# GpSimd's inverse roots in six operations instead of seven, in a graph network of four layers

## The chip, the cores and the metric

The kernel runs on one core of a Trainium2 chip. The metric is the device time of one execution in microseconds (us), the median of several runs. In the profile the engines are PE (TensorE's matmuls), PEld (its weight loads), DVE (VectorE), ACT (ScalarE), POOL (GpSimd) and SP (which issues most transfers).

## The reference

There are 6250 nodes with 128 features each, and 100000 edges. Four residual blocks run one after the other, each on the features after a layer norm and a ReLU: a three-layer graph network with batch-norm constants, one gated layer with an attention over the edges and a batch norm over all nodes, a five-step gated network between an encoder and a decoder, and one last sum over neighbours with a linear layer.

```python
def _layernorm(x, axis=-1, eps=1e-05):
    m = jnp.mean(x, axis=axis, keepdims=True)
    v = jnp.var(x, axis=axis, keepdims=True)
    return (x - m) / jnp.sqrt(v + eps)
...
h = jnp.maximum(_layernorm(x, axis=-1), 0.0)
x = x + _L0_gnn_ref(h, ...)     # h = relu(bn(relu(bn((h + sum over edges of h) @ W1)) @ W2)), 3 times
h = jnp.maximum(_layernorm(x, axis=-1), 0.0)
x = x + _L1_gnn_ref(h, ...)     # attention, GRU, batch norm over the nodes: rsqrt(var + eps)
h = jnp.maximum(_layernorm(x, axis=-1), 0.0)
x = x + _L2_gnn_ref(h, ...)     # encoder, 5 x (sum over edges, GRU), decoder, sigmoid
h = jnp.maximum(_layernorm(x, axis=-1), 0.0)
x = x + _L3_gnn_ref(h, ...)     # (sum over edges of h) @ W.T + b
```

The inverse roots that the change touches are the 1/sqrt(v + eps) of the second, third and fourth layer norm, and the one of the batch norm.

## The kernel before, in words

A sum over the edges is a matrix product with a matrix of edge counts (49 blocks of 128 nodes each way) that the kernel builds once and then reads again for each layer, as bytes. A step g of the main loop takes one block of 128 nodes as stationary operand and a stretch (a third) of the targets: 19, 16 or 14 blocks of columns. The features are split into a high and a low part, so that a step has eight or ten matmuls at L2188: for each bank of PSUM one with `hi` and one with `lo`. Per step DVE cuts the high part (`high`, L2540) and widens its share of the count bytes (`wide`, L2035), ACT copies the high part (`hi`, L2402) and widens the rest, and POOL subtracts to make the low part (`lo`, L2127). PE waits for `hi`, `lo` and ACT's `wide` of step g before the step's first matmul. There are three buffers of each, so these engines can be up to three steps ahead of PE.

The dense work of the layers is spread over the same loop, in pieces ("chunks") of one or two blocks, 25 per layer. A chunk has a fixed step at which each engine does its part (tables CHAIN, LEAVE and ENTER give the distances), and every engine works through its own list in order. POOL has, beside `lo`, these pieces:

- leaving the first network (semaphores `lv_...`): at step g, ahead of `lo` of step g, an inverse root for the chunk's two variances (from DVE's L2641), then three more operations (L2118 to L2120). ACT uses the result three steps later (L2482);
- entering the gated steps: the batch norm's root once (`bn`, then L2099 to L2102, which ACT's L2450 waits for), and for each of 25 chunks an inverse root (from L2598) and L2110, which DVE's L2586 waits for. Some of these chunks come before step 0 of that loop;
- the decoder (`decode`): right behind `lo` of step g an inverse root (from DVE's L2619) and L2137 to L2139, which ACT's L2504 waits for; behind them `lo` of step g + 1.

`inverse_root(y, t, m, var)` is called 76 times: y = (var + eps)^(-0.5) by a power, and then the factor t = 1.5 - 0.5 (var + eps) y^2 of one Newton step, which the caller multiplies into y. Its operands are 128x2 (or 128x1) numbers.

Of the kernel before, what the change touches and what calls it, by code (L numbers as in the profile page):

```python
# [18 lines left out]
ALU = mybir.AluOpType  # L19
# [14 lines left out]
LN_EPS = 1e-5  # L34
# [1834 lines left out]
class Flow:  # L1869
# [95 lines left out]
    def run(self):  # L1965
# [17 lines left out]
        with ExitStack() as tmp, stage(nc, *names) as (block, s):  # L1983
# [31 lines left out]
            def source(layer, k, n=1):  # L2015
                return (net.hN, net.hB)[layer % 2][:, k * P:(k + n) * P]
# [13 lines left out]
            def along(row, n):  # L2030
                return row.rearrange("p (a f) -> p a f", a=1).to_broadcast([P, n, P])
# [29 lines left out]
            @block.sync  # L2061
            def _(e):
                for g in range(total):
                    n, q, k = self.where(g)
                    if g >= row_slots:
                        if g - row_slots < plain:
                            e.wait_ge(s["wide_act"], g - row_slots + 1)
                            e.wait_ge(s["wide_dve"], g - row_slots + 1)
                        else:
                            e.wait_ge(s["weighed"], self.weighed_upto(g - row_slots + 1, -1))  # L2070
                    t0, nt = THIRD_PAIRS[q]
                    e.dma_start(rows[:, g % row_slots, 0:nt * PAIR], net.count[k * P:(k + 1) * P, t0 * PAIR:(t0 + nt) * PAIR])\
                        .then_inc(s[f"row{g % row_slots}"], 16)
                    if final is not None and n + 1 == len(layers) and k == STORE_AT and q == 2:
                        store(e, 0)
                e.wait_ge(s["wide_act"], plain)
                e.wait_ge(s["wide_dve"], plain)
                if attends:
                    e.wait_ge(s["weighed"], self.weighed_upto(total - 1, len(SUMS[self.part_of(total // NB - 1)]) - 1))
                if final is not None:  # L2080
                    store(e, 1)
                    store(e, 2, 0, 2)

            @block.gpsimd
            def _(e):
                ch = Count(e, s["pool"])

                def inverse_root(y, t, m, var):
                    e.tensor_scalar(t, var, LN_EPS, None, ALU.add).then_inc(ch.sem, ch.up()); e.wait_ge(ch.sem, ch.n)  # L2089
                    e.tensor_tensor(y, t, net.root_power[:, 0:y.shape[1]], ALU.pow).then_inc(ch.sem, ch.up()); e.wait_ge(ch.sem, ch.n)  # L2090
                    e.tensor_tensor(t, y, y, ALU.mult).then_inc(ch.sem, ch.up())
                    e.tensor_scalar(m, var, LN_EPS, -0.5, ALU.add, ALU.mult).then_inc(ch.sem, ch.up()); e.wait_ge(ch.sem, ch.n)
                    e.tensor_tensor(t, t, m, ALU.mult).then_inc(ch.sem, ch.up()); e.wait_ge(ch.sem, ch.n)
                    e.tensor_scalar(t, t, 1.5, None, ALU.add).then_inc(ch.sem, ch.up()); e.wait_ge(ch.sem, ch.n)

                for g in self.steps:
                    if self.enter is not None and g == self.head[0].at - 1:
                        inverse_root(bn[:, 2:3], bn[:, 3:4], bn[:, 4:5], bn[:, 1:2])
                        e.tensor_tensor(bn[:, 2:3], bn[:, 2:3], bn[:, 3:4], ALU.mult).then_inc(ch.sem, ch.up()); e.wait_ge(ch.sem, ch.n)  # L2099
                        e.tensor_tensor(bn[:, 5:6], bn[:, 2:3], self.enter.gamma, ALU.mult).then_inc(ch.sem, ch.up()); e.wait_ge(ch.sem, ch.n)  # L2100
                        e.tensor_tensor(bn[:, 6:7], bn[:, 0:1], bn[:, 5:6], ALU.mult).then_inc(ch.sem, ch.up()); e.wait_ge(ch.sem, ch.n)
                        e.tensor_tensor(bn[:, 7:8], self.enter.beta, bn[:, 6:7], ALU.subtract).then_inc(s["factors"], 1)  # L2102
                    for c in self.entering_at(g - ENTER["root"]):
                        u = c.made % 2
                        y, t, m = inv[u][:, 0:c.blocks], root[u][:, 0:c.blocks], off[u][:, 0:c.blocks]
                        e.wait_ge(s["seen"], 2 * c.made - 1)
                        if c.made > 2:
                            e.wait_ge(s["even"], c.made - 2)
                        inverse_root(y, t, m, mv[u][:, 0:c.blocks, 1])
                        e.tensor_tensor(y, y, t, ALU.mult).then_inc(s["rooted"], 1)  # L2110
                    for c in self.due(g - LEAVE["root"], "leave"):
                        u = c.late % 2
                        y, t, m = inv[u][:, 0:c.blocks], root[u][:, 0:c.blocks], off[u][:, 0:c.blocks]
                        e.wait_ge(s["lv_seen"], self.blocks_upto(c))
                        if c.late > 2:
                            e.wait_ge(s["lv_even"], c.late - 2)
                        inverse_root(y, t, m, mv[u][:, 0:c.blocks, 1])
                        e.tensor_tensor(y, y, t, ALU.mult).then_inc(ch.sem, ch.up()); e.wait_ge(ch.sem, ch.n)  # L2118
                        e.tensor_tensor(m, mv[u][:, 0:c.blocks, 0], y, ALU.mult).then_inc(ch.sem, ch.up()); e.wait_ge(ch.sem, ch.n)
                        e.tensor_scalar(m, m, -1.0, None, ALU.mult).then_inc(s["lv_root"], 1)  # L2120
                    if not 0 <= g < plain:
                        continue
                    n, q, k = self.where(g)
                    e.wait_ge(s["high"], g + 1)
                    if g >= CUT_SLOTS:
                        e.wait_ge(s["used"], g - CUT_SLOTS + 1)
                    e.tensor_tensor(lo[:, g % CUT_SLOTS, :], source(n, k), high[:, g % CUT_SLOTS, :].bitcast(F32), ALU.subtract)\  # L2127
                        .then_inc(s["lo"], 1)
                    for c in self.due(g - CHAIN["scaled"], "decode"):
                        u = c.late % 2  # L2130
                        mean, var = (mv[u][:, 0:c.blocks, i] for i in (0, 1))
                        y, t, m = inv[u][:, 0:c.blocks], root[u][:, 0:c.blocks], off[u][:, 0:c.blocks]
                        e.wait_ge(s["spread"], self.blocks_upto(c))
                        if c.late > 2:
                            e.wait_ge(s["kept"], c.made - 2)
                        inverse_root(y, t, m, var)
                        e.tensor_tensor(y, y, t, ALU.mult).then_inc(ch.sem, ch.up()); e.wait_ge(ch.sem, ch.n)  # L2137
                        e.tensor_tensor(m, mean, y, ALU.mult).then_inc(ch.sem, ch.up()); e.wait_ge(ch.sem, ch.n)
                        e.tensor_scalar(m, m, -1.0, None, ALU.mult).then_inc(s["scaled"], 1)  # L2139
                    for c in self.due(g - CHAIN["bias"], "decode"):  # L2140
                        e.wait_ge(s["kept"], c.made)
                        x = net.xN[:, c.cols].rearrange("p (b f) -> p b f", f=P)
                        e.tensor_tensor(x, x, along(layers[c.layer].after.next_bias, c.blocks), ALU.add).then_inc(s["biases"], 1)
# [711 lines left out]
```

## Time and profile before

| | |
|---|---|
| median of 3 runs | 4120.48 us (4119.42 to 4122.16) |
| the profiled execution | 4127.06 us, of which the span of its instructions is 4125.4 us |
| busy in the span | PE 3764.2 us (91%), DVE 3059.2 us (74%), ACT 2492.8 us (60%), POOL 1375.4 us (33%) |
| granted TensorE clock, mean | 0.992 of full speed |

The engines run beside one another, so the busy shares do not add up. Where PE has no gap, only its own work sets the time. What the other engines do matters where PE waits for them.

### The profile page before, as it was taken

How to read it: one execution, taken by the hardware profiler on the slowest of the kernel's cores; microseconds unless marked ns; L12 is line 12 of the kernel's file. 1: busy time of each engine (PE TensorE's matmuls, PEld its weight loads, DVE VectorE, ACT ScalarE, POOL GpSimd, SP SyncE). 2: the span in 40 equal slices, each digit the busy share in tenths (PEclk: the TensorE clock that was granted, in tenths of full speed). 3: DMA queues.
4: the chain of work that ended last, by engine and by line, in shares of the span. 5: the costliest groups of instructions: out<-in, count | busy, mean ns of one | idle time of the engine just before them, and what ended most of it. 6: DMA issues, size and time to landing. Idle time of an engine off the chain costs nothing.

```text
span 4125.4 us, 60005 instructions
## 1 busy us (share of the span) xinstructions
PE 3764.2 (91%) x17331; PEld 2941.7 (71%) x17331; DVE 3059.2 (74%) x5526; ACT 2492.8 (60%) x4754; POOL 1375.4 (33%) x2017
## 2 busy tenths in 40 slices
PE   0118889999999999999899999999999999999999
PEld 0116678888888644555688888888888888887887
DVE  9989956576677778877668667766866866786685
ACT  1119956656656787777565655565565565566555
POOL 0011135533545320000361343244244234456624
PEclk9999999999999999999899999999999999999999
DMA  2019964544543322221143344344344334433444
GB/s 63 0 39 365 364 205 124 142 128 125 145 127 105 95 68 77 73 63 54 55 115 108 107 127 120 107 126 123 109 119 124 108 106 128 119 99 105 115 133 135
DMA packets 234210, 489.83 MB, mean 119 GB/s; under 512 B 32579, under 2 KB 100924, under 8 KB 233495
## 3 DMA queue, kind: packets, MB, share of 16 engines
q1 hardware_dynamic: 213084, 432.93, 36.5%
q0 software_dynamic: 7856, 46.93, 3.1%
q10 hardware_dynamic: 12938, 6.05, 0.7%
q8 instruction: 146, 2.39, 0.2%
q14 instruction: 186, 1.52, 0.1%
HBM read 396.99 MB, written 43.87 MB: 107 GB/s over the span
## 4 chain that ended last, share of the span: by engine, by line
PE 50%; issue 0%; POOL 0%; ACT 0%; DVE 0%; ACTq 0%; POOLq 0%
PE ps L2188 40%; PE ps L2306 3%; PE ps L2307 3%; PE ps L2308 1%; PE ps L2309 1%; PE ps L2350 1%; PE ps L2336 0%; PE ps L2292 0%; PE ps L2331 0%; PE ps L2220 0%; PE ps L2226 0%; PE ps L2211 0%; ACT wide L2035 0%; PE ps L2203 0%; POOL inv L2090 0%
## 5 line engine op out<-in xcount | busy, mean ns | idle before, releaser
L2188 PE MATMUL ps<-wide,hi 128*128 128x512 f32 (+2 forms) x5537 | 2138.3, 389 | 26.0 <-issue 11.7
L2188 PE MATMUL ps<-wide,lo 128*128 128x512 f32 (+2 forms) x5537 | 2078.0, 379 | 0.0
L2035 DVE CAST wide<-ring 128x1536 fp32r<-128x1536 uint8 (+2 forms) x1274 | 1310.0, 1028 | 559.7 <-PE ps L2188 555.0
L2188 PEld LDWEIGHTS ps<-wide,hi 128*128 128x128 f32 x5537 | 1042.7, 188 | 230.9 <-issue 33.0
L2188 PEld LDWEIGHTS ps<-wide,lo 128*128 128x128 f32 x5537 | 1044.3, 189 | 186.0
L2035 ACT CAST wide<-ring 128x768 fp32r<-128x768 uint8 (+1 forms) x1274 | 1152.9, 905 | 3.1 <-DMA ring<-count 2.3
L2402 ACT CAST hi<-high 128x128 fp32r<-128x128 f32 x1274 | 381.4, 299 | 993.8 <-PE ps L2188 618.3
L2127 POOL TENSOR_TENSOR lo<-hN,high 128x128 fp32r<-128x128 f32 x686 | 566.2, 829 | 761.1 <-PE ps L2188 468.6
L2127 POOL TENSOR_TENSOR lo<-hB,high 128x128 fp32r<-128x128 f32 x588 | 498.8, 849 | 762.1 <-PE ps L2188 544.8
L2184 PE MATMUL ps<-hN,hB 128*128 128x512 f32 (+1 forms) x1274 | 525.1, 569 | 5.6 <-DVE aggT L2365 4.2
L2395 ACT ACTIVATE hN<-aggT,source_scores 128x512 f32<-128x512 f32 (+1 forms) x637 | 428.7, 695 | 118.0 <-PE ps L2184 86.7
L2531 DVE TENSOR_TENSOR hN<-hN,ring 128x512 f32<-128x512 f32 (+1 forms) x637 | 402.4, 667 | 109.3 <-ACT hN L2395 104.3
L2184 PEld LDWEIGHTS ps<-hN,hB 128*128 128x128 f32 x1274 | 241.1, 191 | 263.5 <-issue 209.0
L2556 DVE SCALAR_TENSOR_TENSOR room<-ps,b2h,room 128x256 f32<-128x256 f32 (+1 forms) x125 | 59.8, 478 | 247.9 <-ACT room L2423 247.9
L2540 DVE TENSOR_SCALAR high<-hN 128x128 int32<-128x128 int32 x686 | 234.8, 342 | 10.2 <-POOL lo L2127 4.3
L2540 DVE TENSOR_SCALAR high<-hB 128x128 int32<-128x128 int32 x588 | 204.5, 348 | 0.9 <-POOL lo L2127 0.9
L678 ACT ACTIVATE aggT<-ps 128x1024 uint16<-128x1024 f32 x196 | 165.5, 846 | 26.5 <-PE ps L628 26.4
L474 PE MATMUL ps<-ident,aggT 128*128 128x128 f32 x112 | 27.6, 427 | 168.3 <-DVE aggT L184 168.3
L2307 PE MATMUL ps<-hT,wT 128*128 128x256 f32 (+1 forms) x600 | 175.8, 375 | 0.0
L2423 ACT ACTIVATE room<-ps,b2s 128x256 f32<-128x256 f32 (+1 forms) x250 | 103.8, 466 | 117.9 <-PE ps L2309 117.5
L628 PEld LDWEIGHTS ps<-right,left 128*128 128x128 bf16 x1225 | 99.5, 158 | 97.5 <-DVE left L585 46.7
L2089 POOL TENSOR_SCALAR states_bn<-states_bn 128x1 f32<-128x1 f32 x1 | 0.2, 230 | 505.5 <-POOLq L144 505.5
(248 smaller groups left out, 3499.0 us busy)
## 6 DMA issues: line engine op xcount, KB each, us to landing
ring<-count SPq DMA_DIRECT2D x490, 320.0 KB, 2.9
ring<-count SPq DMA_DIRECT2D x441, 256.0 KB, 2.6
ring<-count SPq DMA_DIRECT2D x490, 224.0 KB, 2.5
wide<-aggT POOLq DMA_DIRECT2D x49, 896.0 KB, 6.5
count<-aggT SPq DMA_DIRECT2D x49, 800.0 KB, 4.2
xN<-in_x ACTq DMA_DIRECT2D x1, 2744.0 KB
out<-xN SPq DMA_DIRECT2D x1, 1064.0 KB
out<-xN SPq DMA_DIRECT2D x1, 896.0 KB
```

Of the source, the lines that this page charges most:

```text
L678: e.activation(rows[k % ROW_BUFFERS][:, t0 * P:t1 * P], ps[:, bank:bank + 2, :].rearrange("p b f -> p (b f)") [:, 0:(t1 - t0) * P], ACT.Co ...
L2035: return copy(wide[:, g % WIDE_SLOTS, c0:c1].rearrange("p (t u f) -> p t u f", u=2, f=P), rows[:, g % row_slots, c0:c1].rearrange("p (t f ...
L2127: e.tensor_tensor(lo[:, g % CUT_SLOTS, :], source(n, k), high[:, g % CUT_SLOTS, :].bitcast(F32), ALU.subtract)\
L2184: ins = e.matmul(ps[:, c, 0:size], source(n, k), weights(g, c), start=k == 0, stop=k == NB - 1, skip_group_check=True)
L2188: ins = e.matmul(ps[:, c, 0:size], part[:, g % CUT_SLOTS, :], wide[:, g % WIDE_SLOTS, w0:w0 + size], start=k == 0 and part is hi, stop=k = ...
L2306: e.matmul(o, gates_of(c)[g_], net.aggT[:, c.cols], start=True, stop=False)
L2307: e.matmul(o, gru.w_state[g_], net.hT[:, c.cols], start=False, stop=True)
L2395: e.activation(weights(g, c), layers[n].target_scores[:, sums_at(q, c)], ACT.Sigmoid, bias=layers[n].source_scores[:, k:k + 1]).then_inc(s ...
L2402: e.copy(hi[:, g % CUT_SLOTS, :], high[:, g % CUT_SLOTS, :].bitcast(F32)).then_inc(s["hi"], 1)
L2423: e.activation(room[i][u][:, 0:c.size], ps[:, bank, i * PAIR:i * PAIR + c.size], ACT.Sigmoid, bias=self.step(c).b_sum[i]).then_inc(s["rz"], 1)
L2531: e.tensor_tensor(gate, gate, rows[:, g % row_slots, c0:c1].rearrange("p (t f u) -> p t u f", u=2, f=P), ALU.mult).then_inc(s["weighed"], 1)
L2540: e.tensor_scalar(high[:, g % CUT_SLOTS, :], source(n, k).bitcast(I32), HIGH_BITS, None, ALU.bitwise_and)\
```

## The change

The value var + eps stays in t from the first operation and serves both the power and the Newton step. y times y goes to m, is multiplied into t, and the constants -0.5 and 1.5 are applied by one operation with two constants. The operation that made -0.5 (var + eps) afresh is gone. Waits and semaphores stay otherwise as they were, and nothing else moves.

```diff
                 def inverse_root(y, t, m, var):
                     e.tensor_scalar(t, var, LN_EPS, None, ALU.add).then_inc(ch.sem, ch.up()); e.wait_ge(ch.sem, ch.n)
                     e.tensor_tensor(y, t, net.root_power[:, 0:y.shape[1]], ALU.pow).then_inc(ch.sem, ch.up()); e.wait_ge(ch.sem, ch.n)
-                    e.tensor_tensor(t, y, y, ALU.mult).then_inc(ch.sem, ch.up())
-                    e.tensor_scalar(m, var, LN_EPS, -0.5, ALU.add, ALU.mult).then_inc(ch.sem, ch.up()); e.wait_ge(ch.sem, ch.n)
+                    e.tensor_tensor(m, y, y, ALU.mult).then_inc(ch.sem, ch.up()); e.wait_ge(ch.sem, ch.n)
                     e.tensor_tensor(t, t, m, ALU.mult).then_inc(ch.sem, ch.up()); e.wait_ge(ch.sem, ch.n)
-                    e.tensor_scalar(t, t, 1.5, None, ALU.add).then_inc(ch.sem, ch.up()); e.wait_ge(ch.sem, ch.n)
+                    e.tensor_scalar(t, t, -0.5, 1.5, ALU.mult, ALU.add).then_inc(ch.sem, ch.up()); e.wait_ge(ch.sem, ch.n)
```

## Rows read from the trace of the kernel before

**Rows 1.** The page's busy times by engine: us, share of the span, instructions.
```profile
PE 3764.2 (91%) x17331; PEld 2941.7 (71%) x17331; DVE 3059.2 (74%) x5526; ACT 2492.8 (60%) x4754; POOL 1375.4 (33%) x2017
```

**Rows 2.** Busy us (and instructions) by stretch: PE, PEld, DVE, ACT, POOL, clock, DMA.
```profile
2300.00:3560.00 1260.00, 1258.27 (x5937) 1062.12 (x5936) 884.59 (x1545) 741.14 (x1453) 480.42 (x536) 1.00 0.42 118
3776.00:3780.00 4.00, 3.62 (x18) 3.09 (x19) 2.29 (x5) 3.06 (x7) 2.79 (x5) 1.00 0.21 62
3785.00:3789.00 4.00, 3.65 (x11) 3.04 (x12) 1.57 (x3) 2.59 (x6) 2.64 (x5) 0.64 0.33 97
3909.00:3913.00 4.00, 3.97 (x11) 3.33 (x12) 0.63 (x1) 1.56 (x4) 1.45 (x3) 0.57 0.31 81
3913.00:3917.00 4.00, 4.00 (x20) 3.39 (x19) 2.74 (x4) 2.50 (x4) 2.85 (x3) 1.00 0.30 83
```

**Rows 3.** Who waited for whom: us in total, times, the longest.
```profile
PE ps L2188 <- issue: 11.7, 10, 2.8
...
PE ps L2188 <- ACT hi L2402: 3.7, 5, 1.0
...
ACT hB L2504 <- POOL off L2139: 19.4, 17, 2.3
...
DVE room L2586 <- POOL inv L2110: 3.4, 5, 1.1
```

**Rows 4.** Timeline of a leaving chunk: start us, us, instruction, [idle before <- put down to].
```profile
1321.87 0.45 POOL L2127 TENSOR_TENSOR lo<-hN,high 128x128 fp32r<-128x128 f32 x1
...
1322.42 0.47 PE L2188 MATMUL ps<-wide,hi 128*128 128x512 f32 x1 [0.95 <-ACT hi L2402]
```

**Rows 5.** Timeline of a decoder chunk around 3760 to 3766 us.
```profile
3763.08 0.69 DVE L2035 CAST wide<-ring 128x1024 fp32r<-128x1024 uint8 x1
3763.16 0.66 POOL L2093 TENSOR_TENSOR root<-root,off 128x2 f32<-128x2 f32 x1
...
3765.25 0.22 POOL L2139 TENSOR_SCALAR off<-off 128x2 f32<-128x2 f32 x1
3765.43 0.46 POOL L2127 TENSOR_TENSOR lo<-hN,high 128x128 fp32r<-128x128 f32 x1
...
3765.99 0.67 DVE L2540 TENSOR_SCALAR high<-hN 128x128 int32<-128x128 int32 x1 [1.16 <-POOL lo L2127]
...
3765.99 0.76 PE L2188 MATMUL ps<-wide,hi 128*128 128x512 f32 x1 [2.81 <-issue]
```

**Rows 6.** Timeline of PE: three more of the decoder's gaps.
```profile
3776.38 0.47 PE L2188 MATMUL ps<-wide,hi 128*128 128x512 f32 x1 [1.40 <-issue]
...
3785.35 0.47 PE L2188 MATMUL ps<-wide,hi 128*128 128x512 f32 x1 [2.25 <-issue]
...
3909.03 0.66 PE L2188 MATMUL ps<-wide,hi 128*128 128x384 f32 x1 [1.95 <-issue]
```

**Rows 7.** Timeline of POOL: part of an inverse root with nothing in its way.
```profile
1221.64 0.20 POOL L2091 TENSOR_TENSOR root<-inv 128x2 f32<-128x2 f32 x1
1221.92 0.19 POOL L2092 TENSOR_SCALAR off<-mv 128x2 f32<-128x2 f32 x1
1222.20 0.20 POOL L2093 TENSOR_TENSOR root<-root,off 128x2 f32<-128x2 f32 x1
1222.48 0.22 POOL L2094 TENSOR_SCALAR root<-root 128x2 f32<-128x2 f32 x1
```

**Rows 8.** The operation that goes, by shape: busy us, mean ns of one, idle before.
```profile
L2092 POOL TENSOR_SCALAR off<-mv 128x2 f32<-128x2 f32 x72 | 29.1, 405 | 6.1
```

**Rows 9.** Timeline of POOL: the first of six decoder chunks that follow one another.
```profile
3708.90 0.70 POOL L2089 TENSOR_SCALAR root<-mv 128x2 f32<-128x2 f32 x1 [1.17 <-DVE mv L2619]
```

**Rows 10.** Timeline of the entry to the gated steps: the batch norm's root and step 0.
```profile
2006.48 0.19 POOL L2092 TENSOR_SCALAR states_bn<-states_bn 128x1 f32<-128x1 f32 x1
...
2008.38 0.98 ACT L2450 ACTIVATE room<-hT,states_bn 128x128 f32<-128x128 f32 x2 [1.06 <-POOL states_bn L2102]
...
2033.20 0.41 PE L2188 MATMUL ps<-wide,hi 128*128 128x384 f32 x1 [2.13 <-ACT hi L2402]
```

## The prediction, made before the changed kernel was run

> **What bounds the kernel now.** The page's first part comes first. The changed lines run on POOL, which is busy 33% of the span, while PE is busy 91% [rows 1]. That alone would say that a shorter POOL program is worth nothing, but it is an average. The second view is busy time by stretch: from 2300 to 3560 us PE is busy 1258 of 1260 us [rows 2], so there PE's own work sets the time and nothing on POOL can. No root is computed there either. The roots sit in three other places, and the third view, who waited for whom, shows PE idle in front of a step's first matmul there: 10 times for 11.7 us in the decoder's layer, 5 times for 3.7 us while the first network is left (there put down to ACT's `hi`) [rows 3], and once for 2.13 us at the entry to the gated steps [rows 10].
>
> The view of waits does not name POOL for any of these, so I went to the timeline. At 1321.87 us POOL's `lo` begins, right behind a root, and takes 0.45 us; it ends at 1322.32, and PE starts at 1322.42 after 0.95 us of idleness [rows 4]. In the decoder `lo` runs from 3765.43 to 3765.89 and PE starts at 3765.99, after 2.81 us [rows 5]. Both times 0.10 us lie between the end of `lo` and PE's start. I read every one of these gaps in the same way, and PE's start is 0.10 us behind the end of `lo` in all of them, at the entry too. So the last thing to arrive is `lo`, which has to wait in POOL's queue until the root in front of it is done. That is where this change can act: not in POOL's busy time, but in some sixteen places where a chain on POOL is the last to end.
>
> **The operation that goes.** With nothing in its way an inverse root's operations start 0.28 us apart: L2091 at 1221.64, L2092 at 1221.92, L2093 at 1222.20, L2094 at 1222.48 [rows 7]. L2092 has no wait in front of it and the others have one, and yet the distance is the same; so the missing wait does not make L2092 cheaper, and each root gets shorter by 0.28 us. The mean of L2092 over its 72 wide calls is 405 ns [rows 8], because DVE holds it up at times. The changed L2094 has two constants, as L2092 had, and the same shape; L2092 takes 0.19 us where L2094 takes 0.22 [rows 7]. The fusion therefore costs nothing, and might give 0.03 us. I count 0.28 us a root. The lower bound is 0, where the time is lost again to a later hold. In all, 76 roots times 0.28 us are 21 us of POOL's time, of which only what lies in the gaps counts.
>
> **Leaving the first network.** There are 25 roots here, and 5 gaps of 0.74 us in the mean (3.7 / 5) [rows 3]. Each is longer than 0.28 us, so each gives all of it: 5 x 0.28 = 1.4 us. The remaining roots end ahead of PE's need and give nothing. Bounds: 0.9 us (two of the five lose half to a later hold) and 2.2 us (the holds fall better).
>
> **The decoder.** 25 roots and 10 gaps, 11.7 us in all [rows 3]. The gaps that I looked at are 2.81, 1.40, 2.25 and 1.95 us [rows 5, 6]; the remaining six come to 3.3 us. Ten gaps at 0.28 us would give 2.8 us; some of the six are a little shorter than that, so take 2.7. But six chunks, from the root at 3708.90 to the one that ends in the gap of 2.81 us, follow each other in a loop. ACT's L2504 waits for POOL's L2139 (17 times, 19.4 us in all) [rows 3], ACT then makes its part for DVE, and DVE's result starts the next root, which waited 1.17 us for it [rows 9]. PE is ahead of this loop and only meets it at the end of a chunk. Hence all six chains bring the next one forward, 6 x 0.28 = 1.7 us at the last gap. Three of these six meet a gap of their own and are in the 2.7 already, with about 0.8 us; that adds 0.9 us: 3.6 us, and I take 3.4. Bounds: 2.0 and 4.5 us.
>
> **The entry.** The batch norm's root delays ACT's L2450, which idles 1.06 us for it [rows 10]: 0.28 us. Then the timeline shows eight chunks' roots before step 0, which PE reaches 2.13 us too early [rows 10]. Nine roots at 0.28 us are 2.5 us, the upper bound. But DVE waited for these roots only 5 times [rows 3], and in between PE and DVE set the pace. The batch norm's root alone is the lower bound, 0.3 us. I take half of the upper bound, 1.3 us.
>
> **TensorE's clock.** The granted clock is 0.57 in the stretch from 3909, behind the gap of 1.95 us, and 0.64 in the one from 3785, behind 2.25 us, but 1.00 in the one from 3776, behind 1.40 us [rows 2, 6]; and the first matmul behind the gap of 2.81 us takes 0.76 us, where it is 0.47 us behind the shorter one [rows 5, 6]. So three gaps were followed by a stretch in which the clock fell from its upper level, 2.4 GHz, to the lower, 1.2 GHz. From 3909 to 3913 PE did 11 matmuls, in the next 4 us 20 [rows 2]: (20 - 11) / 20 x 4 = 1.8 us lost for each. The change shortens these gaps, the 1.95 to some 1.65 us. I take one of the three falls as gone, 1.8 us less a little for its uncertainty, 1.6 us. Bounds: 0 and 5.4 us.
>
> **Sum.** 1.4 + 3.4 + 1.3 + 1.6 = 7.7 us. The profiled execution took 4127.06 us, 6.6 us above the median; it would become 4119.4 us, and the median 4120.48 - 7.7 = 4112.8 us.
>
> **A rule against simple counting.** L2093 starts at 3763.16, when DVE's widening has run since 3763.08, and takes 0.66 us instead of 0.20; it ends 0.05 us behind the widening [rows 5, 7]. So POOL's small operations stand still while such a widening runs. The Trainium skill's page "SBUF — State Buffer" (section "SBUF: two separate sides") says that VectorE and GpSimd share a port pair as an exclusive lock, held for the whole instruction, and that the one that comes second is blocked fully; the trace agrees here. By that rule the gain of one root is no fixed 0.28 us but either more or less, as the shortened chain falls between the widenings. It is a rival below; the sum does not use it.
>
> **Rivals.**
> - *Hidden anyway.* POOL is idle two thirds of the time, the view of waits names POOL nowhere as what PE waits for, and a gap of "issue" [rows 3] could be a wait of the sequencer. Then the time is 4120.5 us. Against it speak the 0.10 us at every gap [rows 4, 5]. Chance 0.10.
> - *Chains slip ahead of a widening.* L2093 lost 0.66 - 0.20 = 0.46 us to one hold [rows 5, 7]. If seven of the fifteen gaps lose one hold fewer, 3.2 us more are gained, and with a second fall of the clock gone (1.8 us) the time is 4112.8 - 5.0 = 4107.8 us. For it speaks that a root with its tail and `lo` meets one to three widenings. Against it: one operation less can also move a later operation under the next widening. Chance 0.18.
> - *Slower.* The same hold in the other direction: at 3765.99 DVE's L2540 takes 0.67 us behind a POOL operation [rows 5]. Were POOL's larger operations now to begin just ahead of DVE's, each of the 25 decoder chunks could delay DVE by some 0.45 us, 11.3 us in all: 4131.8 us. It decides only where DVE's `wide` is last at PE. In the row it ends at 3763.77, 2.2 us ahead of PE's start [rows 5], so several holds would have to meet in one step. Chance 0.03.
> - *A small part only*, 2 to 4 us, where holds eat the gain and all three falls of the clock stay: 4117.5 us. Chance 0.09.
> - That the change does not do what it says is hardly possible: one instruction per root is gone.
>
> **How the numbers follow.** My forecast has 0.60, with a range of its own from 4109.5 to 4116 us. 0.2% are 8.2 us, about what a measurement of this kernel can tell from no change, and 4120.48 - 8.2 = 4112.2 lies just beside the forecast. Of its 0.60 I put 0.24 on the far side. With the slipping chains faster has 0.24 + 0.18 = 0.42, slower 0.03, and the rest, 0.55, is within 0.2%. The range of 8 in 10 goes from 4108 (into the slipping chains) to 4118.5 us (past the small part, short of "hidden").
>
> **What would show it.** In the profile after, POOL has 76 instructions fewer and L2090 is followed by three operations of the root, 0.28 us apart where nothing holds them. The decoder's ten gaps sum to 7 to 9 us instead of 11.7, those of the leaving stage to about 2.3 instead of 3.7, and `lo` still ends 0.10 us ahead of PE at each. From ACT's L2450 behind the batch norm's root to step 0 of the gated loop it was 24.8 us (2033.20 - 2008.38) [rows 10]; it becomes 23.8. From 2300 to 3560 nothing changes. At most two stretches of the decoder's layer run at the lower clock. I am wrong if the gaps shrink and the time does not (then something else waits in the same places), if the gaps keep their lengths, or if the clock falls more often than before.

## The result, and the profile after

The changed kernel took 4105.56 us in the median of 7 runs (4104.65 to 4106.21), the kernel before 4119.71 us in 7 runs on the same chip (4118.72 to 4122.16). The ratio is 0.9965, 95% interval [0.9955, 0.9975]: 14.2 us, or 0.34%, faster. The forecast was 7.7 us and a time of 4112.8 us, and 4105.6 us lies below the range that began at 4108.0. The direction was right, the size nearly double.

The profiled execution took 4105.15 us, with a span of 4103.5 us. Against the span of 4125.4 us before these are 21.9 us, but 7.3 of them lie ahead of the first step of the main loop (543.2 instead of 550.5 us), where no changed instruction runs; another profile of the kernel before started its loop at 543.4 us. They do not come from the change, and below they are left out.

The page's busy line (us, share, instructions) answers [rows 1]: POOL has 76 instructions and 24 us fewer. The waits of the same kernel answer [rows 3].

```profile
PE 3755.9 (92%) x17331; PEld 2936.9 (72%) x17331; DVE 3058.7 (75%) x5526; ACT 2492.7 (61%) x4754; POOL 1351.6 (33%) x1941
```
```profile
ACT hB L2503 <- POOL off L2138: 13.0, 17, 2.0
...
PE ps L2187 <- issue: 9.5, 9, 2.0
...
DVE room L2585 <- POOL inv L2109: 1.8, 3, 0.8
...
PE ps L2187 <- ACT hi L2401: 1.0, 1, 1.0
```

Lines from old 2093 on have become one lower. PE's wait for ACT's `hi` fell from 3.7 to 1.0 us and that of the decoder from 11.7 to 9.5 us. The latter now holds three gaps from elsewhere as well (1.07 us at the entry, 0.21 and 0.32 us while leaving), so 7.9 us belong to the decoder.

The windows of the kernel after (busy us by stretch, then the granted clock) answer [rows 2]: from 2300 to 3560 us nothing has changed, and behind the gaps of 1.96 and 1.67 us, at 3767.37 and 3888.74 us, the clock stays at its upper level.

```profile
2300.00:3560.00 1260.00, 1258.26 (x5933) 1062.04 (x5932) 888.51 (x1548) 740.84 (x1455) 476.74 (x537) 1.00 0.42 118
3768.00:3772.00 4.00, 4.00 (x21) 3.37 (x20) 2.21 (x5) 2.76 (x5) 2.80 (x5) 1.00 0.44 109
3889.00:3893.00 4.00, 4.00 (x20) 3.38 (x20) 1.78 (x3) 2.53 (x5) 2.42 (x4) 1.00 0.31 82
```

PE's timeline in the decoder, after; the four rows are the same steps as those in [rows 5, 6], in the order of 2.81, 1.40, 2.25 and 1.95 us. Three of them gave about 0.3 us or less, the first 1.41 us.

```profile
3749.91 0.47 PE L2187 MATMUL ps<-wide,hi 128*128 128x512 f32 x1 [1.40 <-issue]
...
3758.71 0.47 PE L2187 MATMUL ps<-wide,hi 128*128 128x512 f32 x1 [1.21 <-issue]
...
3767.37 0.47 PE L2187 MATMUL ps<-wide,hi 128*128 128x512 f32 x1 [1.96 <-issue]
...
3888.74 0.41 PE L2187 MATMUL ps<-wide,hi 128*128 128x384 f32 x1 [1.67 <-issue]
```

**How one operation of 0.28 us took a gap of a whole us.** The clearest place is the entry, two chunks ahead of step 0. First the kernel before, POOL's and DVE's timelines (start us, us):

```profile
2028.18 0.93 POOL L2094 TENSOR_SCALAR root<-root 128x2 f32<-128x2 f32 x1
2029.20 0.20 POOL L2110 TENSOR_TENSOR inv<-inv,root 128x2 f32<-128x2 f32 x1
2029.48 0.21 POOL L2089 TENSOR_SCALAR root<-mv 128x2 f32<-128x2 f32 x1
```
```profile
2028.09 0.95 DVE L2035 CAST wide<-ring 128x1536 fp32r<-128x1536 uint8 x1
2029.43 0.60 DVE L2586 TENSOR_SCALAR room<-xN,mv,inv 128x128 f32<-128x128 f32 x2 [0.39 <-POOL inv L2110]
```

Then the same chunk in the kernel after, and PE's step 0:

```profile
2016.24 0.19 POOL L2093 TENSOR_SCALAR root<-root 128x2 f32<-128x2 f32 x1
2016.51 0.19 POOL L2109 TENSOR_TENSOR inv<-inv,root 128x2 f32<-128x2 f32 x1
2016.79 0.94 POOL L2089 TENSOR_SCALAR root<-mv 128x2 f32<-128x2 f32 x1
```
```profile
2016.71 0.95 DVE L2035 CAST wide<-ring 128x1536 fp32r<-128x1536 uint8 x1
2017.57 0.59 DVE L2585 TENSOR_SCALAR room<-xN,mv,inv 128x128 f32<-128x128 f32 x2
```
```profile
2020.75 0.41 PE L2187 MATMUL ps<-wide,hi 128*128 128x384 f32 x1 [1.07 <-issue]
```

Before, the root's last operation began 0.09 us behind a widening and stood still under it (0.93 us for 0.22). DVE then waited 0.39 us for the root. After, the root is done at 2016.70, 0.01 us ahead of the widening. So this root is not held and DVE does not wait for it. The hold has not vanished: it falls on the first operation of the next root, L2089, which takes 0.94 us instead of 0.21. But that root now begins 0.13 us behind the end of DVE's `mv`, where it began 1.44 us behind it before, and the gap ahead of step 0 goes from 2.13 [rows 10] to 1.07 us.

While the first network is left it is `lo` that slips out. The rows are POOL's and DVE's at one step, first before and then after:

```profile
1308.48 0.90 POOL L2127 TENSOR_TENSOR lo<-hN,high 128x128 fp32r<-128x128 f32 x1
1308.38 0.69 DVE L2035 CAST wide<-ring 128x1024 fp32r<-128x1024 uint8 x1 [1.23 <-PE ps L2188]
```
```profile
1299.95 0.46 POOL L2126 TENSOR_TENSOR lo<-hN,high 128x128 fp32r<-128x128 f32 x1
1300.40 0.97 DVE L2035 CAST wide<-ring 128x1024 fp32r<-128x1024 uint8 x1 [1.19 <-PE ps L2187]
```

Before, `lo` began 0.10 us behind a widening and took 0.90 us; after, it takes 0.46 us and is done as the widening begins. PE's gap of 0.77 us at this step is gone.

**Where the time came from.** The stages, from PE's timeline: leaving from the first matmul of step 300 to that of step 380; entry from PE's transposition of the gated steps' weights (L2149 before, begun together with the batch norm's root) to step 0 of the gated loop; decoder from step 1040 to 1180, beside which the decoder's 25 chunks run (called the decoder's layer here). Steps are counted through both loops, so step 0 of the gated loop is step 392. "Falls" are stretches of the decoder's layer with the granted clock at 1.2 GHz.

| kernel (operations in a root) | leaving | entry | decoder | falls |
|---|---|---|---|---|
| before (7) | 180.9 | 28.0 | 362.2 | 3 |
| after (6) | 178.0 | 25.3 | 352.9 | 0 |

2.9 + 2.7 + 9.3 = 14.9 us, which is the result and a little more. The experiments ask three things: does each stage give its part by itself, is it the number of operations that counts, and what is the clock's share.

### The profile page after: what moved, and what is told of

Its sections match the earlier page's. It is cut to its first block, busy times and chain, and to the rows that moved or that the text cites. A ratio compares the mean times of both kernels' runs of the same rounds, so it can differ in the third digit from the quotient of the medians.

```text
span 4103.5 us, 59929 instructions
## 1 busy us (share of the span) xinstructions
PE 3755.9 (92%) x17331; PEld 2936.9 (72%) x17331; DVE 3058.7 (75%) x5526; ACT 2492.7 (61%) x4754; POOL 1351.6 (33%) x1941
## 4 chain that ended last, share of the span: by engine, by line
PE 50%; issue 0%; ACT 0%; DVE 0%; POOL 0%; ACTq 0%; POOLq 0%
PE ps L2187 40%; PE ps L2305 3%; PE ps L2306 3%; PE ps L2308 1%; PE ps L2307 1%; PE ps L2349 1%; PE ps L2335 0%; PE ps L2219 0%; PE ps L2291 0%; PE ps L2330 0%; PE ps L2225 0%; PE ps L2210 0%; ACT wide L2035 0%; PE ps L2202 0%; PE ps L2154 0%
## 5 line engine op out<-in xcount | busy, mean ns | idle before, releaser
L2089 POOL TENSOR_SCALAR states_bn<-states_bn 128x1 f32<-128x1 f32 x1 | 0.2, 228 | 506.6 <-POOLq L144 506.6
```

## The experiments

The theory, called A in the expectations, is the one above: `lo` (or at the entry the root) is late behind the root's chain; a shorter root gives 0.28 us in every gap and more where the chain slips out from under a widening; fewer falls of the clock follow from shorter gaps. The rivals are told with the run that tests them.

**The kernel before once more.**

> The kernel before, unchanged, run and profiled once more. In the two profiles the first step of the main loop begins at 550.5 us before and 543.2 us after, ahead of the first changed instruction; and before has three stretches of the lower clock in the decoder's layer, after none. Theory A (the gain of 14 us is that of the chains on POOL: shorter chains in PE's gaps, holds by DVE's widenings that are missed, and falls of the clock that follow long gaps): the three falls come again behind the gaps of 1.95, 2.25 and 2.81 us, the decoder's gaps sum to 11.7 us again, the time is 4119.7 us, and the first 550 us differ by some us from profile to profile. Theory B (the surplus over the forecast is a difference between executions): falls or gaps of another number and length, and a time that scatters by 5 us or more.

Measured: 4121.24 us (10 runs), ratio 1.0 [0.9991, 1.001]. Stages 180.7, 28.3 and 359.5 us, two falls in the decoder's layer, and one right behind step 0 of the gated loop that the first profile of before does not have. Without it the stretch from that step on takes 2.7 us less (1547.2 instead of 1549.9). So leaving and entry repeat within 0.3 us, and the falls do not. Nor does one of the decoder's gaps: the one of 1.40 us at 3776.38 [rows 6] is 0.19 us here and no longer than that in the three other profiles of this section that have seven operations in all the decoder's roots. Of PE's idle time in the decoder 12.3 us in the first profile become 11.1 us here. Theory A had expected the same three falls and the same gaps; it missed both. One profile is not enough to price the clock.

**One stage at a time.** `six` is the changed root, `seven` the one before; each kernel calls `six` in one stage and `seven` in the two others. For the leaving stage:

```diff
-                        inverse_root(y, t, m, mv[u][:, 0:c.blocks, 1])
+                        six(y, t, m, mv[u][:, 0:c.blocks, 1])
```

> Six operations only in the 25 roots that leave the first network, seven in all others. Theory A: the shift that the two profiles show over that stage, 2.9 us, so about 4116.8 us; the gaps there shrink as in the changed kernel, those of the entry and the decoder stay. Theory C (plain counting, 0.28 us for each gap, the rest of the gain comes from somewhere else): 1.4 us, 4118.3 us.

> Six operations only in the batch norm's root and the 25 roots of the entry. Theory A: 2.7 us as in the two profiles, about 4117.0 us; nearly all of it before step 0 of the gated loop. Theory C: between 0.3 us (the batch norm's root alone) and 1.3 us, 4118.4 to 4119.4 us.

> Six operations only in the 25 roots of the decoder. Theory A: the profiles show 9.4 us here, 4.8 us of it in shorter gaps and 4.6 us in the three falls of the clock; if the falls vanish here too, 4110.3 us, if one of them stays, 4112. Theory C: 3.4 us and at most one fall gone, 4114.7 to 4116.3 us.

| six operations in | us (11 runs) | ratio to before | leaving | entry | decoder | falls |
|---|---|---|---|---|---|---|
| leaving only | 4118.21 | 0.9991 [0.9982, 1.0] | 178.1 | 28.1 | 359.6 | 2 |
| entry only | 4117.63 | 0.9991 [0.9982, 1.0] | 180.7 | 25.4 | 360.3 | 2, one twice as long |
| decoder only | 4115.54 | 0.9987 [0.9978, 0.9996] | 180.7 | 28.0 | 352.9 | 0 |

Before took 4120.82 us (33 runs). Each stage shortens by itself and leaves the others as they were, to 0.1 us where no fall lies between. By the runs' medians the parts are 2.6, 3.2 and 5.3 us, 11.1 in sum, some 3 us short of the whole; each of the three is uncertain by 3.7 us, so nothing can be made of that difference, and two of the three intervals reach 1.0. The expectations count from 4119.7 us and not from 4120.82. The gains while leaving and at the entry are near theory A's (2.9 and 2.7 us), by the stages above all. In the decoder the time is nearer theory C (3.4 to 5.0 us) than theory A (7.7 to 9.4); only the profile, whose execution was the fastest of the eleven (4112.85 us), has the stage without a fall that A expects.

**Seven operations, but the new data flow.** The rival here: not the number counts but the chain of data, since the operation that went did not depend on the power. This kernel has the changed root and does the removed operation as well, into a tile that nothing reads.

```diff
-                    e.tensor_tensor(m, y, y, ALU.mult).then_inc(ch.sem, ch.up()); e.wait_ge(ch.sem, ch.n)
+                    e.tensor_tensor(m, y, y, ALU.mult).then_inc(ch.sem, ch.up())
+                    e.tensor_scalar(idle[:, 0:y.shape[1]], var, LN_EPS, -0.5, ALU.add, ALU.mult).then_inc(ch.sem, ch.up()); e.wait_ge(ch.sem, ch.n)
```

> The changed kernel with a seventh operation put back where L2092 stood: the same operation, shape and place in POOL's queue, but written to a tile that nobody reads. The data flow is the new one, the number of operations the old one. Theory A (what counts is how long the chain keeps POOL's queue): all of the gain goes, 4119.7 us, within 2 us. Rival D (the gain comes from the new data flow, such as the two constants in one operation or the value that is used twice): the gain stays, 4105.6 us.

Measured: 4120.91 us, ratio 0.9999 [0.999, 1.0008]. Stages 180.5, 28.2 and 359.2 us, two falls in the decoder's layer and one behind step 0. All of it is back: the time is that of the seventh instruction in POOL's queue, and the fused operation as such gives nothing that the stages show.

**Three roots of the decoder.** Only those three of its 25 chunks (the 16th, the 18th and the 25th) that end in the gaps of 2.81, 2.25 and 1.95 us.

```diff
-                        inverse_root(y, t, m, var)
+                        (six if c.late in (16, 18, 25) else seven)(y, t, m, var)
```

> Six operations in only three of the 76 roots: the decoder's chunks 16, 18 and 25, whose gaps of 2.81, 2.25 and 1.95 us were followed by the lower clock. Theory A: each gap shrinks by 0.28 to 0.31 us (0.9 us) and some of the falls go, at 1.5 us each: 4114 to 4118 us; with all three falls gone 4114.2 us. Theory C: 0.9 us, 4118.8 us, and the falls stay.

Measured: 4119.58 us, ratio 0.9996 [0.9987, 1.0005], 2.0 us below before on the same chip; by the time alone theories A and C cannot be told apart. Decoder 358.1 us, one fall. PE's timeline:

```profile
3759.89 0.62 PE L2195 MATMUL ps<-wide,hi 128*128 128x512 f32 x1 [2.56 <-issue]
...
3778.97 0.47 PE L2195 MATMUL ps<-wide,hi 128*128 128x512 f32 x1 [1.96 <-issue]
```

The third gap is 1.66 us. By itself a root takes 0.25 to 0.29 us from the gap behind it: 2.81 to 2.56, 2.25 to 1.96, 1.95 to 1.66. With all roots changed the first gap falls to 1.40 us, in decode_only too. The difference of 1.16 us comes from the decoder's other roots, those ahead of this chunk, as the loop of the prediction has it (five of them at 0.28 would be 1.4 us).

**The low half ahead of the root.** If `lo` is late only because it stands behind a root, it can be put in front. While leaving, `lo` of step g goes ahead of the root of step g; in the decoder, `lo` of step g + 1 does. Nothing but POOL's order changes; both have six operations.

```diff
                     if not 0 <= g < plain:
+                        leave_root(g)
                         continue
...
                         .then_inc(s["lo"], 1)
+                    leave_root(g)
```

> The changed kernel, and in the leaving stage POOL's part lo of step g goes ahead of the root of step g instead of behind it (only the order in POOL's queue; all else equal). Theory A: PE's gaps there wait for lo behind a root, so they close: the rest that the changed kernel still has there, three gaps of 0.21, 0.96 and 0.32 us and some shorter waits, about 2 us, 4103.5 us. Rival E (the chain then delays lo of step g + 1 instead): no change, 4105.6 us, and gaps of the same length one step later.

> The changed kernel, and in the decoder POOL's part lo of step g + 1 goes ahead of the root of step g. Theory A: the six gaps of the decoder that the changed kernel still has (7.9 us in all) are waits for lo behind a root and close for the most part; but the root ends later by one lo (0.46 us), which goes into the loop over ACT and DVE: 6 x 0.46 = 2.8 us lost where it binds. Net 2 to 6 us gained, 4099.6 to 4103.6 us. Rival F (the loop binds, not lo): no gain or a loss, 4105.6 to 4109 us, with the gaps at another engine's word.

Measured: 4105.28 us (0.9959 [0.9946, 0.9973]) and 4106.51 us (0.9965 [0.9951, 0.9978]), where before took 4121.59. Leaving, the stage goes to 176.0 us, and of the gaps 0.13 us is left: there POOL's order is all that was missing, as theory A said. In the decoder A missed: the stage stays (352.7 us). The gaps are now put down to ACT's `hi` and lie one step later. PE's timeline, then POOL's ahead of the first of these gaps, then one of PE's waits:

```profile
3755.63 0.47 PE L2197 MATMUL ps<-wide,hi 128*128 128x512 f32 x1 [2.22 <-ACT hi L2411]
3764.25 0.47 PE L2197 MATMUL ps<-wide,hi 128*128 128x512 f32 x1 [1.47 <-ACT hi L2411]
3772.42 0.47 PE L2197 MATMUL ps<-wide,hi 128*128 128x512 f32 x1 [1.47 <-ACT hi L2411]
```
```profile
3754.21 0.23 POOL L2148 TENSOR_SCALAR off<-off 128x2 f32<-128x2 f32 x1
3754.39 0.72 POOL L2152 TENSOR_TENSOR xN<-xN,b_row 128x256 f32<-128x256 f32 x1
3755.07 0.46 POOL L2102 TENSOR_TENSOR lo<-hN,high 128x128 fp32r<-128x128 f32 x1
```
```profile
PE ps L2345 <- ACT mid L2504: 1.4, 3, 0.5
```

`hi` is named, but PE starts 0.10 us behind the end of `lo` (3755.53) here too: the `lo` that went ahead is in time, and the next step's stands behind the same root, its tail and a bias of 0.72 us (L2152). And as the root now ends later, PE waits for the decoder's chunk itself three times, 1.4 us, at L2345, which the changed kernel does not do. So one `lo` ahead of the root is not enough in the decoder. That the loop of POOL, ACT and DVE binds there, as rival F says, is not shown by these gaps; the 1.16 us of the run before speak for it.

**The changed kernel again, both orders, five and eight operations.** On one chip, beside 15 runs of before at 4121.7 us (4118.9 to 4124.59). The second puts `lo` ahead of the root both while leaving and at the entry. The third leaves the operation with the two constants out, so the factor of the Newton step is not finished. The fourth is the kernel before with one more idle operation.

```diff
                     e.tensor_tensor(t, t, m, ALU.mult).then_inc(ch.sem, ch.up()); e.wait_ge(ch.sem, ch.n)
-                    e.tensor_scalar(t, t, -0.5, 1.5, ALU.mult, ALU.add).then_inc(ch.sem, ch.up()); e.wait_ge(ch.sem, ch.n)
```
```diff
                     e.tensor_tensor(t, y, y, ALU.mult).then_inc(ch.sem, ch.up())
+                    e.tensor_scalar(idle[:, 0:y.shape[1]], var, LN_EPS, -0.5, ALU.add, ALU.mult).then_inc(ch.sem, ch.up())
```

> The changed kernel once more, nothing edited, to stand beside the other three on the same chip. Expected about 4105.6 us, some 14 us below the kernel before; leaving layer about 178.0 us, entry of the gated loop about 25.3, decoder's layer about 352.9, and no stretch at the lower clock. If its profile shows one to three such stretches, their disappearance is a matter of the execution and not of the change, and the clock's share of the gain (about 4.6 us in the pair of profiles) has to be told as chance.

> Six operations, and GpSimd issues the low half of a step's weights ahead of that step's root, both in the leaving layer and in the entry of the gated loop; only the order in GpSimd's queue differs. Theory A (a gap is the low half coming late behind a root, and such a root can be put behind it where VectorE's reader of the root is not what binds): leaving layer 176.0 us instead of 178.0, entry about 24.3 instead of 25.3 as the gap of 1.07 us ahead of step 0 closes; about 3 us below the changed kernel of the same chip, some 4102.6. Rival: the root's reader on VectorE now comes one low half (0.46 us) later and the entry gains nothing or loses up to 0.5 us: about 4103.6 to 4104.1.

> The changed kernel without the operation of the two constants, so the factor of the Newton step is left unfinished and each root takes five operations. Equal steps (every operation taken out is worth the same): another 2.7 us in the leaving layer down to its floor of about 176.0, 2.7 in the entry, 4.8 in the decoder's layer, some 9 us below the changed kernel, about 4096. Theory A (gaps made of 0.28 us for each root in the way, with a hold by a widening of VectorE avoided at some places): uneven by stage, 1.0 to 2.0 in the leaving layer, 0.3 to 1.5 in the entry, 1.5 to 3.5 in the decoder's layer, no clock left to win; about 4099 to 4102.

> The kernel before with one idle operation more in each root (the same as its multiplication, into a tile that nothing reads): eight operations. Equal steps: leaving layer 183.6 us, entry 30.7, decoder's layer 367, some 11 us above the kernel before, about 4131. Theory A: the step from seven to eight differs from that of six to seven by more than 0.5 us in at least two of the three stages (between 0.3 and 4 us each), because what is added beyond 0.28 us for a root is a hold that a late chain runs into or misses; about 4124 to 4133, with three or more stretches at the lower clock.

| operations | us (runs) | ratio to before | leaving | entry | decoder | its gaps | falls |
|---|---|---|---|---|---|---|---|
| 8 | 4128.43 (11) | 1.0018 [1.0009, 1.0027] | 183.2 | 30.6 | 361.9 | 14.8 | 1 |
| 7 | 4121.7 (15) | | 180.7 to 180.9 | 28.0 to 28.3 | 359.5 to 362.2 | 11.1 to 12.3 | 2 or 3 |
| 6 | 4107.03 (5) | 0.9964 [0.9951, 0.9978] | 178.1 | 25.6 | 352.9 | 8.5 | 0 |
| 6, `lo` first | 4105.81 (5) | 0.9963 [0.995, 0.9977] | 175.9 | 24.0 | 354.5 | 8.5 | 1 |
| 5 | 4101.92 (5) | 0.9954 [0.994, 0.9967] | 177.3 | 24.7 | 349.9 | 5.7 | 0 |

(Of seven operations the stages are those of the two profiles of before. "Its gaps": PE's idle us in front of a step in the decoder, counted above 0.12 us.)

*Equal steps fall.* The time goes down by 6.7, 14.7 and 5.1 us from eight operations to five, and the step that was made is by far the largest. While leaving and at the entry eight to seven is worth about 2.5 us each, and seven to six about 2.7 each, as equal steps say; six to five is worth 0.8 and 1.0. Theory A had expected eight to seven to differ from seven to six by over 0.5 us in two stages; it did in one, the decoder (its gaps by 2.4 and 3.8 us against the first profile of before, by 3.6 and 2.6 against the second, so which step is the larger stays open). There were also only two falls, one in the decoder's layer and one behind step 0 of the gated loop, not three or more. That part of A missed. Its numbers for five operations held in the total and two of the three stages; leaving gave 0.8 us, where A said 1.0 to 2.0. What is left of A is the place by place reading: at the entry the five gaps that depend on a root change by 0.26, 0.26, 0.27, 0.63 and 1.12 us from eight to seven, and by 0.33, 0.30, 0.03, 0 and 1.06 us from seven to six: either a small step of about 0.3, or a root that slips out ahead of a widening. Leaving after the change, two gaps are there that were not before (0.96 and 0.32 us). At the first of them L2089 and L2119 are held (0.80 and 0.64 us), and from the end of DVE's `mv` to the start of `lo` it takes 3.93 us, not less than the 3.86 before: a shorter chain also runs into holds.

*The clock.* The profile after has no fall in the decoder's layer, nor has after_again, so that was no accident of one execution. But gap lengths alone do not decide. The kernel with `lo` first has a fall behind the same gap of 1.95 us behind which after has none, and the one with eight operations has its only fall behind 3.13 us and none behind 2.53 us. PE's timeline of the former at the gap, and its window right behind it (granted clock 0.59):

```profile
3766.04 0.47 PE L2191 MATMUL ps<-wide,hi 128*128 128x512 f32 x1 [1.95 <-issue]
```
```profile
3766.00:3770.00 4.00, 3.96 (x12) 3.23 (x13) 1.77 (x3) 2.39 (x6) 2.44 (x4) 0.59 0.35 102
```

and the kernel with eight operations, its gap and the window behind it (1.00):

```profile
3788.61 0.47 PE L2190 MATMUL ps<-wide,hi 128*128 128x512 f32 x1 [2.53 <-issue]
```
```profile
3788.00:3792.00 4.00, 3.39 (x17) 2.90 (x18) 1.77 (x3) 2.84 (x6) 3.01 (x6) 1.00 0.29 81
```

Over all profiles: with seven operations in all the decoder's roots 2, 2, 2, 2 and 3 falls (five profiles), with six 0, 0, 0, 0, 0 and 1 (six profiles). So the falls went with the operation, and yet eight operations had one only. The granted clock of all executions, not only of the profiled ones, points the same way for the whole change: 0.9931 on average over 69 of the kernel before, 0.9944 and 0.9950 over 7 and 5 of the changed one. For the decoder alone it does not: 0.9932 over the 11 of decode_only. Why a given gap is followed by a fall stays open.

*`lo` first.* Both gaps that it aims at are closed, the entry's too: its step 0 has no gap left. Leaving and entry are 3.7 us shorter than in after_again on the same chip; the fall in the decoder's layer took 1.6 back, and the medians differ by 1.2 us with overlapping runs (4104.72 to 4106.93 beside 4104.64 to 4107.32). It beats the kernel before; that it beats the changed one is shown by stage and not by the time.

## Why the prediction was wrong, point by point

**What bounds, and where it acts: right.** `lo` ends 0.10 us ahead of PE at every gap behind a root after as well, from 2300 to 3560 us nothing moved, and undisturbed operations are 0.28 us apart. Of three_chunks each root gave 0.25 to 0.29 us. What failed, 14.2 us instead of 7.7, are the sizes of the clock's term and of the leaving stage, and two places of the clock that stood at nothing.

**The clock, 1.6 us: the step that failed most.** The prediction let one of three falls go. All three went: the decoder's layer has two or three falls with seven operations and none in the two profiles of the changed kernel; that no execution of it has one is not shown. One of them costs 1.6 us: at 3763 us and 3903 us the lag of the second profile of before behind after_again grows by 1.61 and 1.59 us within two steps. That is 3.2 to 4.8 us. Two places were not in the sum. The fall behind step 0 of the gated loop (2.7 us) occurs in three of six profiles with seven operations at the entry and in none of the seven with six or five, where the gap is 1.07 us or less: about 1.35 us on average, an estimate from few profiles. And the stretch at 1.2 GHz in which the entry begins was 20.5 instead of 23.9 us long in every one of those seven. The same matmuls behind the same gap of 0.61 us, PE's timeline before and after:

```profile
2019.71 0.66 PE L2211 MATMUL ps<-ident,room 128*128 128x128 f32 x2 [0.61 <-DVE xN L2592]
2020.17 1.06 PE L2220 MATMUL ps<-room,wT 128*128 128x256 f32 x2
...
2022.89 0.41 PE L2211 MATMUL ps<-ident,room 128*128 128x128 f32 x2 [0.39 <-DVE xN L2592]
```
```profile
2009.16 0.41 PE L2210 MATMUL ps<-ident,room 128*128 128x128 f32 x2 [0.61 <-DVE xN L2591]
2009.41 0.60 PE L2219 MATMUL ps<-room,wT 128*128 128x256 f32 x2
...
2011.50 0.41 PE L2210 MATMUL ps<-ident,room 128*128 128x128 f32 x2 [0.39 <-DVE xN L2591]
```

From gap to gap 3.18 us before and 2.34 after: 0.84 us. All of the clock together is, by this estimate, 5.4 to 7.0 us, two fifths to a half of the gain; 1.6 had been taken, with 5.4 as the upper bound.

**Leaving, 1.4 us: it gave 2.6 to 2.9.** The step that failed is "each gives 0.28". Four of the five gaps closed altogether or nearly so, and two new ones opened: 3.7 us became 1.5. Where a gap closes, PE gains more than its idle time, since its matmuls overlap when they follow one another: in the step of the avoided hold PE's idle of 0.77 us became an overlap of 0.23, so that it gained 1.0 us there. The upper bound, 2.2 us, was too low as well.

**Entry, 1.3 us: it gave 2.7.** Without the 0.84 us of the clock 1.8 us: the batch norm's root 0.33, one chunk 0.30, and 1.06 us ahead of step 0 through the root that slipped out ahead of a widening. From ACT's L2449 (1998.27) to step 0 (2020.75) it is now 22.5 us, not 23.8. The upper bound was 2.5 us.

**Decoder, 3.4 us: right in size.** Without falls the stage gave 3.4 us against the second profile of before and 4.5 against the first; the gaps fell to 7.9 us, inside the 7 to 9 that were named. The loop over six chunks is borne out by the 1.16 us of three_chunks. But the gap of 1.40 us, one of the four that were read, is 0.19 us or less in the four other profiles with seven operations in all the decoder's roots, and 1.21 us after: one execution is no measure of it.

**Sum.** Leaving 2.8, entry without the clock 1.8, decoder 3.4 to 4.5, clock 5.4 to 7.0: 13.4 to 16.1 us, beside 14.2 and 14.7 measured.

**The rivals.** "Chains slip ahead of a widening", with 4107.8 us, was the nearest: chains slipped out as it said, and more falls went. It was given 0.18, though the row on which it rests stood in the prediction. It was costed as an addition of 0.46 us at seven gaps; in fact few places count, but each for up to 1.1 us, and at the entry the hold only passed to the next root. "Hidden" and "a small part only" are refuted, and no stage is slower.

## What to carry to other kernels

Where PE waits at the end of a chain of short operations, the price of one of them is not its duration. Read at each gap what the chain runs into: one instruction of 0.2 us can be worth 1 us where it lets the chain end just ahead of an operation that would hold it, and nothing at the next place. If gaps are followed by falls of the clock, price them all as gone for the upper bound, look at more than one execution first, and ask whether the late operation could not stand ahead of the chain instead (it paid while leaving and at the entry, and not in the decoder, where the next one was late in its place).

## What the runs showed of the hardware

Not every widening of DVE holds POOL. By shape, after (busy us, mean ns of one):

```profile
L2035 DVE CAST wide<-ring 128x1280 fp32r<-128x1280 uint8 x392 | 581.2, 1483 | 65.2 <-PE ps L2187 64.2
L2035 DVE CAST wide<-ring 128x1536 fp32r<-128x1536 uint8 x441 | 424.3, 962 | 295.6 <-PE ps L2187 291.5 <-DMA ring<-count 3.6
L2035 DVE CAST wide<-ring 128x1024 fp32r<-128x1024 uint8 x441 | 305.6, 693 | 191.5 <-PE ps L2187 191.0
```

The form with 1280 columns takes 1.16 ns a column, the others 0.63 and 0.68. In the profile of before, 103 operations of the roots and their tails (the powers left out) began under one with 1280 columns, over 0.1 us ahead of its end, and none took over 0.33 us; of 36 that began so under 1024 columns all took 0.51 us or more, of 44 under 1536 all 0.78 us or more, and in the rows above L2094 ends 0.07 us behind its widening. The forms differ in the trace's own account of them: the source has 5 pairs of blocks in the slower form, 6 and 4 in the others, and the destination is one run each time. The Trainium skill's page "SBUF — State Buffer" (section "Who interferes with whom") says that a VectorE instruction with one input in SBUF holds GpSimd off in the two-port modes and not outside them; the trace agrees, if the slower form is taken as the one outside. The prediction did not tell the forms apart: it would have had to, since a chain under the slow form has nothing to slip out of.
